# Other byte addresses for the turned rows and their helpers in the expert stage of a mixture-of-experts kernel

### What does this kernel compute?

```python
# x: (2, 2048, 256), 8 experts, 2 per token, hidden width 1024
x = _layernorm(x + attention(x, Wq, Wk, Wv))
# router: softmax, top 2, capacity 1280 per expert
pre = jnp.einsum('ech,edh->ecd', expert_inputs, ff_pre_act_weight)
gate = jnp.einsum('ech,edh->ecd', expert_inputs, gate_weight)
expert_out = jnp.einsum('ecd,ehd->ech', pre * jax.nn.silu(gate), ff_post_act_weight)
# each token adds its two weighted expert rows
x = _layernorm(x + ffn(x))
```

### What does the change do?

The start of the tiles `xeT`, `xeTC`, `gate` and `mid` is moved. Counted from the allocations, `wup` starts at byte 61216 of a partition in both kernels, which leaves 32 when divided by 256. `w2` also leaves 32 and `mid2` leaves 224; neither moves.

| tile | rest by 256 before | rest by 256 after |
|---|---|---|
| `wup` high and low | 32 | 32 |
| `xeT` high and low (groups 1 and 2) | 96 | 32 |
| `xeTC` high and low (group 3) | 96 | 64 |
| `gate`, `mid` | 96 | 64 |

Every array is a multiple of 256 bytes long, so all slices of a tile have the rest of its start. No instruction, wait or transfer is added or removed.

```diff
             w2 = [sb(st, f"w2_{s}", [P, FC, D], FP32R) for s in ("hi", "lo")]
+            UP_AT = -(-nc.sbuf_base // 32) * 32
             wup = [sb(st, f"wup_{s}", [P, 2, DC, F], FP32R) for s in ("hi", "lo")]
...
-            spot = {"x": x_at, "route": -(-(route_at + 32) // 64) * 64 - 32}
+            spot = {"x": x_at, "route": route_at + (UP_AT - route_at) % 256}
...
             xT = [over_old("route", f"xeT_{s}", [P, DC, 2 * GA], FP32R) for s in ("hi", "lo")]
+            spot["route"] += 32
             xTC = [over_old("route", f"xeTC_{s}", [P, DC, GC], FP32R) for s in ("hi", "lo")]
             gate = [over_old("route", f"gate{j}", [P, GA], FP32) for j in range(2)]
             mid = [over_old("route", f"mid{j}", [P, GA], FP32) for j in range(2)]
```

### Where does the old version spend its time?

The page is one execution under the profiler, slowest core; times in us unless marked ns, Lnnn a source line. Parts: engine busy times, 40 slices in busy tenths (PEclk is TensorE's granted clock), DMA queues, the critical chain, the costliest instruction groups (busy, mean ns, idle before and its releaser), DMA issues. The chain is left out here.

```text
span 1770.9 us, 31343 instructions
## 1 busy us (share of the span) xinstructions
PE 1639.9 (93%) x12802; PEld 955.4 (54%) x12802; DVE 1143.5 (65%) x1765; ACT 1260.0 (71%) x1357; POOL 278.2 (16%) x231
## 2 busy tenths in 40 slices
PE   7779999999999999999999965599999999999996
PEld 6633333333333333333333322488988998889985
DVE  6657787777776877778777766635454444545466
ACT  7679999999999999999999964424243242433424
POOL 1000000000000000000000010133423415334244
PEclk9969999999999999999999988799999999999998
DMA  5994060240600603206010007023222314323143
GB/s 186 251 213 122 1 86 1 26 61 1 74 13 1 86 2 48 39 1 86 2 48 1 1 25 237 19 58 72 56 69 53 107 15 112 74 55 106 13 131 118
DMA packets 77933, 118.23 MB, mean 67 GB/s; under 512 B 8818, under 2 KB 61851, under 8 KB 77774
## 3 DMA queue, kind: packets, MB, share of 16 engines
q1 hardware_dynamic: 62880, 98.32, 24.2%
q0 software_dynamic: 14880, 17.82, 5.7%
q10 hardware_dynamic: 32, 0.07, 0.0%
HBM read 80.22 MB, written 40.37 MB: 68 GB/s over the span
## 5 line engine op out<-in xcount | busy, mean ns | idle before, releaser
L828 DVE TENSOR_REDUCE sums<-expq 128x1 f32<-128x1536 f32 (+7 forms) x576 | 558.9, 1033 | 182.6 <-ACT expq L804 182.3
L804 ACT ACTIVATE probs<-scores 128x1536 f32<-128x1536 f32 (+1 forms) x384 | 509.8, 1482 | 8.3 <-PE scores L725 8.3
L804 ACT ACTIVATE expq<-scores 128x1536 f32<-128x1536 f32 x320 | 447.6, 1538 | 2.2 <-PE scores L725 0.6
L745 PE MATMUL o_ps<-probs,v 128*32 128x256 f32 (+1 forms) x4864 | 348.6, 368 | 0.0
L725 PE MATMUL scores<-aq,ak 98*128 98x512 bf16 (+3 forms) x1280 | 304.6, 353 | 8.3 <-PEq L577 6.8
L1475 ACT ACTIVATE gate<-up_ps 128x512 f32<-128x512 f32 x128 | 76.6, 598 | 327.0 <-PE up_ps L1289 327.0
L725 PE MATMUL scores<-ak,aq 98*128 98x512 bf16 (+3 forms) x1184 | 265.1, 343 | 22.6 <-ACT probs L804 16.9
L725 PEld LDWEIGHTS scores<-aq,ak 98*128 98x128 bf16 x1280 | 95.2, 98 | 212.7 <-ACT expq L804 76.4
L1289 PE MATMUL up_ps<-xeT_hi,wup_hi 128*128 128x512 f32 x512 | 203.2, 397 | 4.6 <-issue 2.7
L1803 DVE TENSOR_TENSOR mid<-up_ps,gate 128x512 f32<-128x512 f32 x128 | 88.4, 690 | 177.2 <-ACT gate L1475 174.4
L1289 PE MATMUL up_ps<-xeT_lo,wup_hi 128*128 128x512 f32 x512 | 202.2, 395 | 0.0
(11 more groups left out here) (243 smaller groups left out, 1908.8 us busy)
## 6 DMA issues: line engine op xcount, KB each, us to landing
raw<-w_T SPq DMA_DIRECT2D x16, 1024.0 KB, 6.8
split_dram<-parts SPq DMA_DIRECT2D x48, 256.0 KB, 3.5
aq<-split_dram SPq DMA_DIRECT2D x48, 256.0 KB
ak<-split_dram SPq DMA_DIRECT2D x48, 256.0 KB
raw<-wg_T SPq DMA_DIRECT2D x8, 1024.0 KB, 5.1
v_dram<-vst SPq DMA_DIRECT2D x8, 544.0 KB, 5.4
v<-v_dram SPq DMA_DIRECT2D x8, 544.0 KB, 23.7
xT<-x_T SPq DMA_DIRECT2D x8, 512.0 KB, 5.5
```

The source lines that it names most:

```text
L745: last = nc.tensor.matmul(o_ps[g % O_RING][32 * h:32 * h + 32, col:col + w], value(gg, k, h, 32), probs[:, m % 2 * GH + h, at:at + w], sta ...
L804: nc.scalar.activation(dst, src[:, 0:w], ACT.Exp, scale=HD ** -0.5).then_inc(exp_done, 1)
L828: last = nc.vector.tensor_reduce(sums[:, gg % 2, col, h:h + 1], expq[:, at % X_RING, lo:lo + w], AX.X, ALU.add)
```

### What were the times without the change?

| what | value |
|---|---|
| time, median of 3 | 1772.72 us (1772.59 to 1776.18) |
| time of the profiled execution | 1772.7 us, span 1770.9 us |
| TensorE matmul busy | 1639.9 us, 93% of the span, 12802 matmuls |
| TensorE weight load busy | 955.4 us, 54% |
| VectorE busy | 1143.5 us, 65% |
| ScalarE busy | 1260.0 us, 71% |
| expert stage, first to last up product | about 1151.7 to 1744.9 us |

### What did the forecast say?

The prediction took TensorE to bound the expert stage and only matmul pace to matter. It expected a sum of 0 for the first two groups and at most 0.6 us either way in the third: 1772 us, range 1760 to 1780.

### Faster or slower?

About level: a run takes 0.27% less time than it did.

Over 16 executions each the kernel after took 1769.19 us (median, 1766.96 to 1771.59) against 1774.59 us before. The ratio is 0.9973, with a 95% interval of 0.9965 to 0.9980: 0.27% faster, some 4.8 us. The profiled execution of after has a span of 1767.1 us against 1770.9 us.

What follows compares the result with a forecast made beforehand.

Steps and rivals of the forecast that it cites:

- sum of 0: Expert stage: the pace of the first two groups' matmuls was expected to stay, adding 0 us; the same time got 0.43.
- TensorE bounds the expert stage: Expert stage: waits nearly all TensorE, 22% of the span on up products, 10% on down products; only matmul pace can act.
- moving `gate` and `mid` does nothing: Expert stage: VectorE and ScalarE, which read and write `gate` and `mid`, wait for TensorE and not it for them.
- the rest by 256 does not govern the loss: Expert-stage matmuls: 15.8 ns lost at 512 rows and 11.2 ns at 256, taken not to depend on the rest.
- two distances, one pace: Third group, 64 bytes off its weights, and down product, 192 off, both ran at 118 ns; read as distance not mattering.
- the gain, if distance 0 helped: First two groups: losing the row-dependent loss would save 9 ns a matmul, 14 us, ending at 1759 us; faster 0.33.
- a change of 2 ns a product in the third group: Third group, the only one getting distance 32: 2 ns a matmul either way, worth 0.6 us.
- equal rests might collide and double the loss: Weight loads and streamed rows meet in one part of memory: 15.8 ns doubles, adding 24 us, 1797 us; slower 0.24.
- its middle: Whole kernel: the predicted time of 1772 us, with the pace of the first two groups expected to stay.

### Why was the prediction right in its range and wrong in its sum of 0?

The main cause of the outcome: a matmul of 512 rows of the up products follows its predecessor sooner since the rows that it streams were moved against the weights that are loaded beside it, from a distance of 64 to one of 0. The distance here is the byte address of the operand that streams minus that of the operand that is loaded, and of this what is left when it is divided by 256. Over the 1536 such products the mean step, from start to start, fell from 229.7 to 227.2 ns, and that is 2.7 of the 3.3 us by which the expert stage got shorter. That it is this distance was shown from both sides. With only these rows moved the step was 227.15 ns and the time ratio 0.9980 (0.9969 to 0.9991); with the weights moved instead, and the rest of the rows by 256 kept, it was 227.2 ns as well, though that kernel was not faster as a whole (0.9997, 0.9986 to 1.0007), since its third group and its down product lost 1.5 of the 3.3 us. With the rows at a distance of 128 the step was 232.4 ns and the kernel 0.37% slower. Whether it is equal rests by 256 or the one distance of 77,056 bytes that all kernels at 227 ns had is not shown.

- That TensorE bounds the expert stage and only its pace can matter: right. The chain of waits kept its shares, and the stage shortened by 3.3 us, of which 2.7 us in the up products of 512 rows.
- That moving `gate` and `mid` does nothing, since VectorE and ScalarE wait for TensorE there and not it for them: borne out. In the expert stage of the kernel before, TensorE waited for VectorE 2.7 us in all, 0.5 us of it for `mid`. With only these two and the rows of the third group (256 rows) moved, the step of the 512-row products stayed at 229.8 ns and the ratio was 1.0005 (0.9994 to 1.0016).
- That the rest by 256 does not govern the loss, so that the pace of the first two groups stays and the sum is 0: wrong, and this is the step that failed. It rested on two products of 256 rows, the third group at "64 bytes off" and the down product at "192 bytes off", which both ran at 118 ns: "two distances, one pace". They were one distance. The third group streams rows of rest 96 against weights of rest 32, which is 64. The down product streams `w2` of rest 32 against loaded `mid2` of rest 224, which is -192 and, by 256, 64 again. So the equal paces said nothing on whether the distance matters, and they were carried over to 512-row products and to a distance, 0, that no row had. At 512 rows the distances 0, 64 and 128 gave 227.2, 229.7 and 232.4 ns. At 256 rows the third group ran at 119.9 ns at distance 0, at 116.8 at 32 and at 117.8 (in one kernel 113.3) at 64, so there the order is not even the same.
- That the gain, if distance 0 helped, would be 9 ns a product and 14 us: the direction was named, with too large a size. It came to 2.5 ns, or 1536 x 2.5 ns = 3.8 us, of which some was given back in the first and last blocks. At the lower clock (granted 0.50, which is 1.2 GHz) the step was 426 to 427 ns in all six kernels, a row a cycle; at 2.4 GHz that would be 213.3 ns, an estimate, and the products still start 13.9 ns later than that.
- That a change of 2 ns a product in the third group is worth 0.6 us: the size holds. It gained 1.0 ns a product and 0.3 us.
- That equal rests might collide and double the loss, to 1797 us: this did not happen at 512 rows. At 256 rows equal rests did cost 2.1 ns a product, when the weights were moved and the third group came to distance 0 too, 34.17 us against 33.56 us.

The range held the time because the effect was small against it, not because the reasoning behind its middle held. That middle was no change, and the kernel is 0.27% faster (0.20% to 0.35%).

The Trainium skill, in "TensorE: Matmul & The Clock Gate", section "Step-by-step: what each phase is for", says that TensorE has two independent read ports into SBUF and that loading the next weights takes no read bandwidth from the running matmul. Taken to mean that the pace is free of the two addresses, it does not fit the runs: 227.2, 229.7 and 232.4 ns with nothing but addresses changed. Whether the cost arises where the two reads meet is not shown here; no kernel streamed rows without a weight load beside them. The same page, in "Wait — 56ns, not 53.3ns?", gives 215.7 ns for back-to-back matmuls of 512 columns at the full clock; the best mean step here, 227.15 ns, is over that by 11.5 ns.

### What carries over to other kernels?

Where TensorE alone bounds a stage and each matmul has a weight load of its own, the addresses of the two operands against each other are a parameter, here one of 5 ns in 230. Only the distances 0, 64 and 128 were tried with 512 streamed rows, and 0 was best; for another number of rows try anew, as 0 was the worst of three with 256. Judge such a change by the mean distance between starts over all blocks of the stage: kernels with the same distance agreed within 0.2 ns at 512 rows, where 11 executions left the time open by 0.1% either way. And before two equal paces are taken to show that a parameter does nothing, work out its value for both in the same way, here streamed minus loaded by 256, and see that the two values differ.

### What did the runs show of the hardware that was not expected?

- The pace of a matmul of 512 rows, fp32r, with a weight load each, depends on the distance by 256 bytes of streamed rows from weights: 227.2 ns at 0, 229.7 at 64, 232.4 at 128, at a granted clock of 1.00. At a granted clock of 0.50 it was 426 to 427 ns at all three.
- Not all blocks of equal products keep one pace. The down product, whose operands lay at the same rests in all six kernels, ran most blocks at 117.8 ns and some at 113.4: 3 of 20 blocks in the kernel before, in that after and in the two in which only part of the moved tiles moved, 1 with the weights moved, none with the rows 128 bytes off. In the kernel after, and with only the rows of groups 1 and 2 moved, the three were the very blocks ahead of a third group; in the others they were not. As one execution of each kernel was traced, whether the places belong to the kernel or to the execution is not shown. The 512-row products have a second pace too: at a distance of 64, five blocks of 24 ran at 233.3 ns in the kernel before, and five with only the third group, `gate` and `mid` moved, where the others ran at some 229 ns. The cause is open.
- The third group at a distance of 64 bytes ran at the pace of the down block ahead of it, which is at 64 as well: 113.3 ns behind quick blocks, with only the rows of groups 1 and 2 moved, and 117.8 ns behind slow ones, in the kernel before and with the rows 128 bytes off. At a distance of 32 it ran at 116.7 to 116.8 ns behind either. Why is open too.
